# Attention scores as three passes of rounded halves in four row strips, and a new order of all steps

**Profile.** How to read it: one execution, slowest core, us unless ns; L and a number is a source line. 1 busy time by engine, 2 the same in 40 slices (tenths; PEclk the granted TensorE clock), 3 DMA queues, 4 the chain that set the end, 5 groups by cost and what they waited for, 6 DMA issues and landing times.

```text
span 136.6 us, 3369 instructions; the slowest of 8 cores (134.8 to 136.6 us)
## 1 busy us (share of the span) xinstructions
PE 127.8 (94%) x1119; PEld 115.7 (85%) x1119; DVE 115.8 (85%) x404; ACT 91.5 (67%) x249; POOL 76.1 (56%) x154
## 2 busy tenths in 40 slices
PE   5986699899999999999999999999999999999980
PEld 5974689898889697896878869797999999999970
DVE  1698698889999998879899999998788889967993
ACT  3062735388799999799899997982462843683430
POOL 2215177609799579112254969571818789667700
PEclk9999869999999999999999999999999999999998
DMA  3698799640000000000000000000000000101113
GB/s 129 204 285 254 216 298 258 55 37 0 5 2 0 2 5 2 0 0 5 0 0 0 10 0 5 0 0 0 0 5 0 0 5 0 38 15 65 43 38 115
DMA packets 7500, 7.16 MB, mean 52 GB/s; under 512 B 694, under 2 KB 7356, under 8 KB 7484
## 3 DMA queue, kind: packets, MB, share of 16 engines
q1 hardware_dynamic: 7484, 6.95, 18.6%
HBM read 5.90 MB, written 1.05 MB: 51 GB/s over the span
## 4 chain that ended last, share of the span: by engine, by line
PE 85%; DMA 6%; SPq 4%; DVE 1%; ACT 1%; issue 1%; DVEq 0%
PE work L871 52%; PE work L857 15%; PE work L960 6%; PE work L975 6%; DMA adj_n<-in_adj 6%; PE work L948 2%; SPq L336 2%; PE work L983 1%; PE work L919 1%; SPq L330 1%; PE work L884 1%; SPq L339 1%; ACT xt_hl L476 1%; DVE spare L844 1%; SPq L332 0%
## 5 line engine op out<-in xcount | busy, mean ns | idle before, releaser
L509 ACT ACTIVATE heads<-heads,s_neg 128x256 f32<-128x256 f32 x64 | 31.7, 503 | 0.6 <-POOL s_neg L393 0.6
L739 DVE CUSTOM_DVE_ANT_0 heads<-work,adj_n 128x256 f32<-128x256 f32 x64 | 23.4, 418 | 2.2 <-PE work L960 2.0
L871 PE MATMUL work<-w_h,xt_hl 128*128 128x256 f32 (+1 forms) x144 | 19.5, 283 | 0.0
L871 PEld LDWEIGHTS work<-w_h,xt_hl 128*128 128x128 f32 x144 | 17.8, 189 | 0.1
L476 ACT ACTIVATE xt_hl<-work 128x512 fp32r<-128x512 f32 x12 | 7.0, 594 | 16.1 <-PE work L857 15.9
L871 PE MATMUL work<-w_v,xt_hl 128*128 128x384 f32 (+1 forms) x96 | 17.3, 325 | 0.1
L857 PE MATMUL work<-ident,heads 128*128 128x128 f32 x128 | 17.3, 274 | 0.0
L857 PEld LDWEIGHTS work<-ident,heads 128*128 128x128 f32 x128 | 14.3, 140 | 1.4 <-issue 1.0
L871 PEld LDWEIGHTS work<-w_v,xt_hl 128*128 128x128 f32 x96 | 14.7, 194 | 0.7 <-DVE w_v L636 0.3
L393 POOL TENSOR_SCALAR s_neg<-s_top 128x2 f32<-128x2 f32 x32 | 7.2, 227 | 12.0 <-DVE s_top L739 12.0
L871 PE MATMUL work<-left_hl,adj_hl 128*128 128x258 f32 (+1 forms) x96 | 13.2, 284 | 0.0
(11 more groups left out here) (140 smaller groups left out, 300.4 us busy)
## 6 DMA issues: line engine op xcount, KB each, us to landing
x_even<-in_x SPq DMA_DIRECT2D x4, 256.0 KB, 6.1
adj_n<-in_adj SPq DMA_DIRECT2D x4, 256.0 KB, 7.9
heads<-in_L_gnn_Wk SPq DMA_DIRECT2D x4, 256.0 KB, 8.7
out_x<-x_even SPq DMA_DIRECT2D x8, 128.0 KB, 1.8
edge_rows<-in_L_gnn_bk SPq DMA_DIRECT2D x3, 128.0 KB, 6.8
heads<-in_L_gnn_W_v SPq DMA_DIRECT2D x1, 256.0 KB, 3.0
heads<-in_L_gnn_Wv SPq DMA_DIRECT2D x1, 256.0 KB, 5.9
heads<-in_L_gnn_Wq SPq DMA_DIRECT2D x1, 256.0 KB, 8.0
```

What stands on the lines that cost most here:

```text
L509: last = nc.scalar.activation(row_slot(g, h)[:, at], row_slot(g, h)[:, at], ACT.Exp, bias=s_neg[:, g, h, r:r + 1], accum_out=s_sum[:, g, r ...
L739: last = nc.vector.tensor_tensor_reduce(row_slot(g, h)[:, r * N:(r + 1) * N], scores_ps(g, h)[:, r * N:(r + 1) * N], adj_n[:, g, r, :], SC ...
L871: last = nc.tensor.matmul(dst[:, r], lhs(p, k, r), rhs(q, k, r), start=begins, stop=ends)
```

**Timings so far.**

| | value |
|---|---|
| device time, median of 3 runs | 138.96 us (138.82 to 138.98) |
| device time of the profiled execution | 138.37 us |
| its span on the slowest core (core 3) | 136.6 us |
| spans of all cores | 134.8 to 136.6 us |
| TensorE busy (matmuls) | 127.8 us, 94% |
| VectorE busy | 115.8 us, 85% |
| ScalarE busy | 91.5 us, 67% |
| GpSimd busy | 76.1 us, 56% |
| chain that ended last | TensorE 85%, DMA 6% |
| score matmuls (line 960) | 128 instructions, 9.2 us busy, 6% of the chain |

**Computes.**

```python
q, k, v = (proj(Wq, bq), proj(Wk, bk), proj(Wv, bv))
scores = jnp.einsum('bhqd,bhkd->bhqk', q, k) * SCALE
mask = (adj_matrix + bond_matrix)[:, None, :, :]
scores = scores * mask
attn = jax.nn.softmax(scores, axis=-1)
ctx = jnp.einsum('bhqk,bhkd->bhqd', attn, v)
...
h = jnp.maximum(_layernorm(x, axis=-1), 0.0)
x = x + _L1_gnn_ref(h, adj, adj, L1_gnn_Wq, L1_gnn_bq, L1_gnn_Wk, L1_gnn_bk, L1_gnn_Wv, L1_gnn_bv, L1_gnn_Wo, L1_gnn_bo, 256)
```

**Modification.** The rounded halves of q and k become tensors: `q1_hi` and `k1_hi` do what `q1` and `k1` did, with an output in fp32r, and the new steps `q1` and `k1`, all on VectorE, make the remainders into space of `left_hl`. The score product of a head becomes three fp32r matmuls that add up in PSUM. One normalisation of the first layer, one of the second, one of the third and two of the fourth go to ScalarE, the owners of other steps are dealt out anew, and so are the numbers of all steps and the banks. The diff is cut by the other lines of `DUE` and by the table of banks. TensorE's filler transposes at the start go from 24 and 2 to 28.

```diff
...
-    "v1": (2908, 4210, 5101, 7031), "scores": (3077, 3560, 4304, 5122, 6163, 5905, 6964, 7693),
...
+    "scores": (3171, 3903, 4641, 5202, 5748, 6517, 6885, 7763),
...
 OWNER = {
-    "norm0": "VVVV", "split_hi": "VSSSSSSVS", "split_lo": "VVVVGGGGV", "adj_t": "SSSS", "adj_hi": "SSSS",
-    "adj_lo": "VGGG", "qk0": "SSSS", "norm1": "VVGG", "k1": "SSVS", "q1": "SVSS", "v1": "SVSV", "x1_bias": "GGGG",
-    "pt": "SVSVSSSSSVSVVVSSSVSSSVVVSVSVSSSS", "s_wide": "GGGG", "r": "SSSV", "c_hi": "VSSS", "c_lo": "VGGG",
-    "x2_bias": "GGGV", "norm2": "GGVV", "norm3": "VGGG", "alpha": "GGVG", "alpha_hi": "SSSS", "alpha_lo": "GGGG",
-    "xw1": "SSVS", "xw0": "SVSS", "y1_hi": "VSSS", "xw0_bias": "VGGV", "y1_lo": "GGVV",
+    "split_hi": "SSSSSSSSS", "norm0": "VVVS", "split_lo": "VGGVGGGGG", "adj_t": "SSSS", "adj_hi": "SSSS",
+    "adj_lo": "VGGV", "qk0": "SSVS", "norm1": "GSGG", "q1_hi": "SVSS", "q1": "VVVV", "k1_hi": "SSSV", "k1": "VVVV",
+    "v1": "SVSS", "x1_bias": "GVGG", "pt": "SSSSSVVSVSVSVSSVSSSSVSSVSSSVSSSS", "s_wide": "GGGG", "r": "SSSS",
+    "c_hi": "VVSV", "c_lo": "GGGV", "x2_bias": "GGGG", "norm2": "GGSV", "norm3": "GSSG", "xw1": "VSSV",
+    "alpha": "GGVV", "alpha_hi": "SVSS", "alpha_lo": "GVVG", "y1_hi": "SSSS", "xw0": "VSSS", "y1_lo": "GVGV",
+    "xw0_bias": "VGGG",
 }
...
@@ -113,7 +114,7 @@
 }
 WIDE = ("v0_mm", "xw2_mm", "y1_mm", "hid_mm")
 ON_TENSOR = ("adj_turn", "turn0", "v0_mm", "v0_ml", "near_mm")
-IDLE = (24, 0, 0, 0, 2)
+IDLE = (28,)
 
 
 EACH = {"edge_dots": 3, "masked": HEADS, "neg": HEADS, "exp": HEADS, "heads_turn": HEADS, "pt": HEADS, "scores": 2, "context": 2,
@@ -189,8 +190,8 @@
         left_hl = sb("left_hl", [P, G, 2, NT, D + 2], F32R)
         rows = sb("rows", [P, G, NT, D])
         qk0 = sb("qk0", [P, G, NT, 2 * Q0 + 1])
-        q_cols = sb("q_cols", [P, 2, KT, N])
-        k_cols = sb("k_cols", [P, 2, KT, N])
+        q_cols = sb("q_cols", [P, 2, KT, N], F32R)
+        k_cols = sb("k_cols", [P, 2, KT, N], F32R)
         v_rows = sb("v_rows", [P, G, NT, D])
         heads = sb("heads", [P, ROW_RING + COL_RING, NT * N])
         p_rows, p_cols = heads[:, 0:ROW_RING, :], heads[:, ROW_RING:, :]
@@ -304,6 +305,10 @@
 
         def x_in(n, g):
             return (x_even if n == 0 else x_odd)[:, g]
+
+
+        def low_cols(n, g):
+            return left_hl[:, g, n, :, 0:N]
 
         def row_slot(g, h):
             return p_rows[:, (g * H + h) % ROW_RING]
@@ -488,7 +493,7 @@
                                          bias=w_neg[:, g:g + 1], accum_out=w_sum[:, g, 0:1])
                     nc.scalar.activation(w_e[:, g], w_col[:, g], ACT.Exp, bias=w_neg[:, g:g + 1]).then_inc(signal(step, g), 1)
                 for n, (name, dst) in enumerate((("q1", q_cols), ("k1", k_cols))):
-                    if step == name:
+                    if step == name + "_hi":
                         act.wait_ge(*done("bias_cols", 0))
                         if g >= 2:
                             act.wait_ge(*done("scores", g - 2, 1))
@@ -715,6 +720,14 @@
                     add_row(rows[:, g], rows[:, g], bk_row, signal(step, g))
                 for n, (name, dst) in enumerate((("q1", q_cols), ("k1", k_cols))):
                     if step == name:
+                        dve.wait_ge(*done(name + "_hi", g))
+                        for k in range(KT):
+                            last = nc.vector.scalar_tensor_tensor(
+                                out=low_cols(n, g)[:, k], in0=halves(name + "_mm", g, N)[:, k],
+                                scalar=bias_col[:, n, k:k + 1], in1=dst[:, g % 2, k].bitcast(F32), op0=ALU.add,
+                                op1=ALU.subtract)
+                        last.then_inc(signal(step, g), 1)
+                    if step == name + "_hi":
                         dve.wait_ge(*done("bias_cols", 0))
                         if g >= 2:
                             dve.wait_ge(*done("scores", g - 2, 1))
@@ -954,12 +967,14 @@
                 if step == "scores":
                     pe.wait_ge(*done("q1", g))
                     pe.wait_ge(*done("k1", g))
+                    q_hl, k_hl = (q_cols[:, g % 2], low_cols(0, g)), (k_cols[:, g % 2], low_cols(1, g))
                     for r in range(NT):
-                        for i in range(STRIPS):
-                            at = slice(i * HD, (i + 1) * HD)
-                            last = nc.tensor.matmul(scores_ps(g, h * STRIPS + i)[:, r * N:(r + 1) * N],
-                                                    q_cols[at, g % 2, h, r * P:(r + 1) * P], k_cols[at, g % 2, h, :],
-                                                    start=True, stop=True)
+                        for n, (p, q) in enumerate(LEFT_FIRST[0] + LEFT_FIRST[1]):
+                            for i in range(STRIPS):
+                                at = slice(i * HD, (i + 1) * HD)
+                                last = nc.tensor.matmul(scores_ps(g, h * STRIPS + i)[:, r * N:(r + 1) * N],
+                                                        q_hl[p][at, h, r * P:(r + 1) * P], k_hl[q][at, h, :],
+                                                        start=r == 0 and n == 0, stop=r == NT - 1 and n == 2)
                     last.then_inc(signal(step, g, h), 1)
                 if step == "heads_turn":
                     pe.wait_ge(*done("exp", g, h))

```

More of the change, by code:

```diff
@@ L28 @@
 DUE = {
-    "load_x": (0, 580, 824, 1328), "load_w": (165, 903, 982, 745, 1170, 2407, 2644, 2565, 2723),
[5 rows of a table removed]
[L35 to L38, removed]
@@ L39 @@
-    "w_exp": (1579, 2563, 2627, 3911), "vrow_mm": (1631,), "w_prob": (1689, 2642, 2766, 4270),
[7 rows of a table removed]
[L47 to L62, removed]
[3 rows of a table removed]
-    "h_lo": (7509, 8329, 8992, 10372), "u2_ml": (7805, 8467, 9113, 10498), "u_hi": (7875, 8535, 9181, 10566),
[7 rows of a table removed]
@@ L74 @@
-    "e_relu": (9681, 10231, 11488, 11771), "e_exp": (9767, 10356, 11575, 11857), "alpha": (9839, 10433, 11644, 11929),
-    "alpha_hi": (9973, 10665, 11717, 12063), "alpha_lo": (10073, 10906, 11790, 12137),
[7 rows of a table removed]
-    "x_out": (11705, 11306, 12055, 12263, 12596, 12817, 12941, 12974),
-    "store": (11753, 11353, 12103, 12310, 12644, 12865, 12989, 13034),
+    "load_wqk": (0,), "load_x": (85, 580, 745, 1012), "load_w": (250, 933, 1407, 1486, 1249, 1091, 2565, 2644, 2723),
[5 rows of a table added]
+    "adj_t": (899, 1298, 1628, 1973), "adj_hi": (963, 1362, 1729, 2071), "adj_lo": (1031, 2317, 2178, 2640),
@@ new lines @@
+    "v0_ml": (1034, 1688, 1992, 2536), "bias_turn": (1107,), "qk0": (1128, 1933, 2086, 2629), "bias_cols": (1157,),
+    "near_mm": (1221, 2066, 2148, 2822), "w_own": (1379, 2179, 2252, 2986), "w_all": (1444, 2272, 2801, 3143),
+    "w_max": (1487, 2314, 2866, 3353), "w_exp": (1564, 2359, 2944, 3398), "load_edge": (1565,),
[8 rows of a table added]
+    "scores": (3171, 3903, 4641, 5202, 5748, 6517, 6885, 7763),
+    "masked": (3514, 3803, 3284, 3386, 4169, 4085, 4016, 4454, 4873, 4735, 4804, 5001, 5293, 5395, 5463, 5532, 5925,
+        5857, 6340, 6136, 6725, 6656, 6794, 6923, 7052, 7364, 7279, 7647, 7939, 8339, 7870, 8211),
@@ new lines @@
+    "neg": (3600, 3967, 3517, 3501, 4277, 4293, 4122, 4539, 4958, 4821, 4889, 5086, 5396, 5542, 5558, 5617, 6010,
+        5942, 6461, 6268, 6810, 6741, 6924, 7008, 7153, 7449, 7365, 7732, 8119, 8456, 7973, 8332),
+    "exp": (3624, 3991, 3842, 3525, 4331, 4430, 4233, 4576, 5049, 4903, 5539, 5195, 5440, 5637, 5736, 5834, 6079,
+        5981, 6590, 6393, 6859, 7204, 6958, 7057, 7302, 7691, 7401, 7789, 8143, 8533, 8041, 8434), "orow": (3599,),
+    "heads_turn": (3812, 4114, 3984, 3674, 4455, 4827, 4411, 4721, 5367, 5056, 5705, 5325, 6155, 6028, 6432, 6070,
+        6246, 6113, 6743, 6701, 7013, 7484, 7160, 7441, 7526, 7843, 7886, 7928, 8301, 8676, 8212, 8634),
@@ new lines @@
+    "x1_bias": (4138, 4652, 3720, 3983),
+    "pt": (3940, 4185, 4089, 3794, 4528, 4941, 4523, 4783, 5660, 5294, 5768, 5393, 6265, 6178, 6494, 6205, 6345,
+        6226, 6811, 6763, 7154, 7547, 7499, 7521, 7595, 7940, 8241, 8007, 8386, 8843, 8289, 8696),
+    "context": (4307, 5098, 5924, 6597, 7056, 7659, 8344, 8953), "s_inv": (4719, 6054, 7347, 8645),
+    "s_wide": (4752, 6210, 7381, 8715), "r_turn": (4870, 6474, 7569, 8911), "r": (5002, 6542, 7643, 8973),
+    "c": (5227, 6991, 7810, 9075), "c_hi": (5361, 7120, 7888, 9147), "c_lo": (5412, 7170, 7989, 9193),
@@ new lines @@
+    "x2_mm": (5514, 7202, 7971, 9249), "edge_shares": (5720,), "edge_weights": (5828,),
[3 rows of a table added]
+    "h_lo": (6862, 8135, 9014, 9885), "u2_ml": (6965, 8253, 9153, 10054), "u_hi": (7155, 8337, 9221, 10153),
[7 rows of a table added]
+    "edge_mm": (9819, 10032, 11003, 11505), "e_relu": (9871, 10074, 11071, 11547),
+    "xw0_ml": (10768, 9889, 12007, 12342), "e_exp": (9958, 10256, 11158, 11634),
+    "alpha": (10029, 10417, 11225, 11709), "alpha_hi": (10202, 10784, 11297, 11782),
[5 rows of a table added]
```

(13 more changed lines are left out.)

**Predicted.** The prediction took TensorE to bound the kernel; the scores save it 3.0 us, but VectorE then sets the pace from 31 to 92 us, leaving 138.96 - 1.5 = 137.5 us, range 135.5 to 139.5 us.

**Outcome.** The edit cost 0.92% of the run time.

| | before | changed |
|---|---|---|
| device time, median | 138.63 us (137.26 to 139.86, 20 runs) | 139.80 us (138.39 to 140.27, 20 runs) |
| ratio, 95% interval | | 1.0092 (1.0065 to 1.0119) |
| profiled execution: device time, longest span | 138.37, 136.6 us | 139.80, 137.7 us |
| TensorE busy | 127.8 us | 126.9 us |
| VectorE, ScalarE busy | 115.8, 91.5 us | 114.5, 98.2 us |

What follows compares the result with a forecast made beforehand.

Steps and rivals of the forecast that it cites:

- The start hangs on the loads and I give it no gain.: Before and after the 31 to 92 us stretch TensorE does the same work; the start was given no gain.
- The step of 0.70 us for a block of scores in place of 1.08, 3.0 us in all: Score blocks on TensorE: six fp32r passes, 0.70 us for 1.08, 0.38 us less in each of 8, 3.0 us.
- The step of VectorE with 59.5 us from 31 to 92 us, which sets the pace and leaves a gain of 1.5 us: From 31 to 92 us VectorE rises from 56.7 to about 59.5 us, above TensorE's 57.9; stretch shortens by some 1.5 us.
- The other way out, where TensorE waits 0.6 us at each block for the remainders and the time is 140.8 us: Rival at the 8 score blocks: late remainders idle TensorE 0.6 us each, 4.8 against 3.0 gained, 140.8 us; slower chance 0.22.

**Why the prediction was wrong.**

**The main cause.** The change loads w_qk ahead of the first graph's x. That one swap, made alone in the kernel before, gave a ratio of 1.010 (1.002 to 1.018, from three executions: a median of 139.95 against 139.03 us), as much as the whole change lost; undone in the changed kernel, it took the ratio from 1.009 to 1.002 (0.998 to 1.006). With the swap the first statistics start at 5.5 to 5.9 us on seven of eight cores of the changed kernel, in place of 3.4 to 4.2 us. TensorE has run out of filler transposes by then and stands idle for 0.9 to 2.7 us. The cores at full clock get 0.6 us longer by it. And on more cores the granted clock falls to half (1.2 GHz) for some 3.5 us: on 34% of them in the changed kernel and 79% with the swap alone, on 19% before and 19% in the changed kernel with the swap undone. A core on which it fell is 1.5 to 2.0 us longer, and the slowest of eight cores sets the time. With the swap and 36 fillers in place of 24, 3% of the cores fell, and the kernel took 138.7 us, the same as before.

Which idle stretch brings the fall is open. With the swap alone it came at 9 to 10 us, right behind the gap after the fillers or one for the adjacency. In the changed kernel's profile it came at 16 us, behind a second wait of TensorE of 1.49 us at 14.3 us. That wait belongs to the new order and is there with the swap undone too, so for the changed kernel the link from the swap to the clock is the share of cores, and not a chain seen in one trace.

**"The start hangs on the loads and I give it no gain."** This is the step that failed. The prediction took the start as unchanged, though the new numbers of the list change the order of the loads. It should have given the start a price of its own, and read the clocks of all cores: one core of before already stood at 0.984, with 0.81 granted from 15 to 24 us, so that the slowest core was known to be one with a fallen clock.

**The step of 0.70 us for a block of scores in place of 1.08, 3.0 us in all.** This term of the sum was mis-sized as well. The mechanism was right (four strips together, fp32r passes of 0.12 us), but the six passes were counted alone. A block costs about 0.2 us beyond its passes, in the old form too: its four fp32 passes of 0.216 us make 0.86 of the 1.08 us. The trace shows 0.1 us of it ahead of the second pass and 0.1 us behind the last, where TensorE goes from the full array to strips and back; that the switch is the reason is not shown. The block took 0.91 us, and eight blocks save 1.4 us. With the scores of before put back into the changed kernel it took 140.8 us against 139.8 us, so the new scores are worth up to 1.0 us (0.7 us by the ratios). The Trainium skill, page "TensorE: Matmul & The Clock Gate", section "Measured speedup vs the span model", has 3.07 times for four row strips of 512 columns in place of four times; as an estimate by that section of the Trainium skill, six passes would take 6 x 0.117 x 4/3.07 = 0.91 us, and four fp32 passes 4 x 0.216 x 4/3.07 = 1.13 us. The trace has 0.91 and 1.08 us, and it shows the cost at the ends of a block and not in each pass.

**The step of VectorE with 59.5 us from 31 to 92 us, which sets the pace and leaves a gain of 1.5 us.** VectorE's load was close (58.7 us of 61), the conclusion was not. VectorE's load did not set the pace. With the remainders left out and the fp32 scores back, VectorE was busy for 51.8 us of the 61 in place of 58.7, and the cores at full clock got longer by 1.0 us and not shorter. TensorE is idle for 2.0 us of the 61 in the changed kernel, where it was idle for 0.13 us before, and with the remainders left out it still stood idle for 1.35 us from 31 to 45 us. The new order puts the product with w_k right behind the transposes that it needs, with nothing between them. Moving a VectorE step so that the bank came free earlier changed the wait's releaser from VectorE to ScalarE and not the span (135.3 against 135.2 us).

**The sum of it.** On cores at full clock the span goes from 135.4 to 135.8 us: 1.0 us less for the scores, 0.6 us more for the late x (the changed kernel has 135.2 us without it), and so 0.8 us more for the rest of the new order. That rest is a difference of medians and was not run by itself; TensorE's two new waits (1.49 us at 14.3 us, 1.1 us at 35 us) lie in it, and what each costs at the end is open. The device time went up by 1.2 us, from 138.6 to 139.8 us. Of that, 0.4 us are these spans. Another 0.3 us lie outside the spans: device time less the longest span is 1.8 us in the kernels with the old order and 2.1 us in each one with the new, and what makes them is open. About 0.5 us is then left for the clock, again as a difference. So even with the loads put right the new order eats what the new scores gain.

**The other way out, where TensorE waits 0.6 us at each block for the remainders and the time is 140.8 us.** It had a near time by chance and the wrong place. In the changed kernel no such wait is among the long ones; in the new order the remainders are ready in time. They cost when they are put into the old order: with the new scores alone it took 144.6 us, and TensorE waited 4.8 us behind them, 1.5 us of it at score blocks and 3.3 us at transposes.

**What to carry to other kernels.**

A list that fixes the order of every engine also fixes the order of the loads: read the first microseconds of a new order as a change by itself. If the first data come later than the fillers last, it can cost the delay, and on a share of the cores the clock as well (here 0.6 to 1.1 us of span on every core at full clock, and 34 to 79% of the cores with a fall in place of 19%). With eight cores, look at the span and the clock of every core in every execution: a loss may lie not in the typical core but in how often one of eight is unlucky. And count what a block of small matmuls costs from its first start to the next step's start, as a pass count leaves out what is paid at its ends.

**What was not expected of the hardware.**

- The fall of the clock differs from core to core under nearly the same idle time. In the changed kernel core 0 stood idle for 2.71 us and again for 1.49 us and kept 1.00; core 2 stood idle for 1.60 and 1.49 us, and its clock fell to 0.50 at about 16 us.
- Twelve more filler transposes, which ended at 7.1 to 8.5 us and still left up to 1.8 us idle, took the share of cores with a fallen clock from 19 of 24 to 2 of 80.
- Issuing x 0.5 us later (at 1.22 in place of 0.72 us) made its first use some 1.8 us later on five to seven of the eight cores, and hardly later on the others. 128 KB of w_qk stand ahead of it in the queue; that these delay it beyond the later issue was not isolated.
- A block of matmuls in four strips costs about 0.2 us beyond its passes, once, in fp32 (1.08 us for four passes of 0.216) as in fp32r (0.91 us for six of 0.117).
- The length of an idle stretch alone does not tell in these traces whether the clock falls: in the kernel before, a core kept 1.00 behind 1.19 us, and with the swap of the loads one fell behind 1.22 us; in the changed kernel one kept 1.00 behind 2.71 us.
